# Order of work in two FFN passes: where weight splits, gathers, a small load and the combine weights stand

## The edit

Only the FFN's order of work changes. The loop that makes low halves ahead of the gathers ends after eight weights instead of twelve; the other ten are made one after each gather from the third on. ScalarE makes the high halves of weights 6 and 7 ahead of the first shared unit's high half, that of weight 8 after the last shared unit, and those of 9 to 17 one in each iteration of the block loop from `i = 0`; it made them among and after the shared units before, but for the last two. The Exp of the softmax and VectorE's combine weights move from behind the block loop to ahead of it. The router weight is loaded first, and ScalarE waits for it alone, no longer for the bias as well.

```diff
--- before.py
+++ after.py
@@ -30,7 +30,7 @@
 RING = 7
 HOT = NB + 1
 RAW_FIRST = 3
-SPLIT_FIRST = 12
+SPLIT_FIRST = 8
 SLOTS = 8
 PAIRS = SLOTS // 2
 
@@ -224,7 +224,8 @@
         ht_lo = a.sb("ht_lo", [P, 2, P], F32R)
 
         x_loaded = [a.sem(f"x_loaded{b}") for b in range(NT // 2)]
-        small_loaded = a.sem("small_loaded")
+        rw_loaded = a.sem("rw_loaded")
+        bias_loaded = a.sem("bias_loaded")
         w_loaded = [a.sem(f"w_loaded{s}") for s in range(RING)]
         xn_stored = a.sem("xn_stored")
         tri_ones = a.sem("tri_ones")
@@ -289,14 +290,14 @@
                     sp.wait_ge(wlo_ready, q - RING + 1)
                 sp.dma_start(w_raw[:, q % RING, :], w_ffn[q]).then_inc(w_loaded[q % RING], 16)
 
+            sp.dma_start(rw[:].rearrange("p k e -> p (k e)"), w_router).then_inc(rw_loaded, 16)
             if x_in is not None:
                 in_v = x_in.rearrange("(b t p) d -> b p t d", p=P, t=2)
                 for b in range(NT // 2):
                     sp.dma_start(x[:, 2 * b:2 * b + 2, :], in_v[b]).then_inc(x_loaded[b], 16)
-            sp.dma_start(rw[:].rearrange("p k e -> p (k e)"), w_router).then_inc(small_loaded, 16)
             if consts_in is not None:
                 sp.dma_start(consts[:], consts_in[0]).then_inc(consts_in[1], 16)
-            sp.dma_start(bias_b[:], bias.partition_broadcast(P)).then_inc(small_loaded, 16)
+            sp.dma_start(bias_b[:], bias.partition_broadcast(P)).then_inc(bias_loaded, 16)
             for q in range(RING):
                 load_weights(q)
             xn_v = xn_dram.rearrange("(t p) d -> p t d", p=P)
@@ -387,7 +388,7 @@
                     act.wait_ge(down_done, n - 1)
                 act.activation(hid_hi[:, n % 2, :], hid[:, n % 2, :], ACT.Copy).then_inc(hhi_ready, 1)
 
-            act.wait_ge(small_loaded, 32)
+            act.wait_ge(rw_loaded, 16)
             act.activation(rw_parts[:, :, 0, :], rw[:], ACT.Copy).then_inc(rw_hi_ready, 1)
             norm.scalar_first(act)
             norm.scalar(act)
@@ -395,20 +396,18 @@
             for q in range(RAW_FIRST, 6):
                 split_high(q)
             silu_unit(0)
-            split_high(6)
-            split_high(7)
+            for q in range(6, SPLIT_FIRST):
+                split_high(q)
             high_unit(0)
             silu_unit(1)
-            split_high(8)
             high_unit(1)
             silu_unit(2)
-            split_high(9)
             high_unit(2)
-            split_high(10)
             silu_unit(3)
             high_unit(3)
-            for q in range(11, NEXP - 2):
-                split_high(q)
+            act.wait_ge(exp_in, 1)
+            act.activation(prob[:], prob[:], ACT.Exp).then_inc(exp_ready, 1)
+            split_high(SPLIT_FIRST)
 
             def tokens_high(j):
                 act.wait_ge(xt_done, j + 1)
@@ -435,15 +434,12 @@
                     act.wait_ge(y_stored[m % PAIRS], 16 * (m // PAIRS + 1))
                 act.activation(rows[:, SLOTS + j % SLOTS, :], bank[:, 6 + j % 2, 0:D], ACT.Copy).then_inc(y_even, 1)
 
-            late = iter(range(NEXP - 2, NEXP))
+            late = iter(range(SPLIT_FIRST + 1, NEXP))
             for i in range(-2, NB + 1):
                 if i + 2 < NB:
                     tokens_high(i + 2)
                 if 0 <= i + 1 < NB:
                     silu_block(i + 1)
-                if i + 1 == NB:
-                    act.wait_ge(exp_in, 1)
-                    act.activation(prob[:], prob[:], ACT.Exp).then_inc(exp_ready, 1)
                 if 0 <= i < NB:
                     hidden_high(i)
                 if 0 <= i - 1 and (i - 1) % 2 == 0:
@@ -459,7 +455,7 @@
             norm.vector(dve, None if x_in is None else x_loaded)
             if consts_in is not None:
                 dve.wait_ge(consts_in[1], 16)
-            dve.wait_ge(small_loaded, 32)
+            dve.wait_ge(bias_loaded, 16)
 
             def product(n):
                 dve.wait_ge(silu_ready, n + 1)
@@ -556,41 +552,6 @@
             step(dve.tensor_reduce(top[:], logit[:], X, ALU.max))
             dve.tensor_tensor(prob[:], logit[:], over_experts(top[:]), ALU.subtract).then_inc(exp_in, 1)
             add_shared(1)
-
-            def tokens_low(j):
...
-            for i in range(-2, NB + 1):
-                if i + 2 < NB:
-                    tokens_low(i + 2)
...
             dve.wait_ge(exp_ready, 1)
             for k in range(TOPK):
                 last = dve.tensor_tensor(placed[:, k, :, :], pick[:, k, :, :], prob[:], ALU.mult)
@@ -601,6 +562,41 @@
             for k in range(TOPK):
                 last = dve.scalar_tensor_tensor(cw[:, k, :], picked[:, k, :], 0.5, ksum[:], ALU.mult, ALU.mult)
             step(last)
+
+            def tokens_low(j):
...
+            for i in range(-2, NB + 1):
+                if i + 2 < NB:
+                    tokens_low(i + 2)
...
             for t in range(NT):
                 dve.wait_ge(y_gathered[t], 16 * TOPK)
                 dve.scalar_tensor_tensor(x[:, t, :], rows[:, TOPK * t, :], cw[:, 0, t:t + 1], x[:, t, :], ALU.mult, ALU.add)\
```

More of the change, by code:

```diff
@@ L558, in _ @@
             add_shared(1)
+            dve.wait_ge(exp_ready, 1)
+            for k in range(TOPK):
+                last = dve.tensor_tensor(placed[:, k, :, :], pick[:, k, :, :], prob[:], ALU.mult)
+            step(last)
+            step(dve.tensor_reduce(picked[:], placed[:], X, ALU.add))
+            step(dve.tensor_tensor(ksum[:], picked[:, 0, :], picked[:, 1, :], ALU.add))
+            step(dve.reciprocal(ksum[:], ksum[:]))
+            for k in range(TOPK):
+                last = dve.scalar_tensor_tensor(cw[:, k, :], picked[:, k, :], 0.5, ksum[:], ALU.mult, ALU.mult)
+            step(last)
             def tokens_low(j):
@@ L592, in _ @@
                     result_out(i - 1)
[L594 to L603, removed]
             for t in range(NT):
```

## The computation

```python
def ffn(x):                                   # x: 1024 x 256, after layernorm
    logits = x @ router_w.T
    scores = softmax(logits)
    _, idx = top_k(logits + router_bias, 2)
    w = take_along_axis(scores, idx); w = w / w.sum(-1)
    out = shared(x)                           # silu(x @ Su) * (x @ Sg) @ Sd
    for e in range(16):
        out += combine[:, e] * ((silu(x @ Wu[e]) * (x @ Wg[e])) @ Wd[e])
    return out

x = x + 0.5 * ffn(layernorm(x))
x = x + attention(layernorm(x))
x = x + 0.5 * ffn(layernorm(x))
```

## Where the time went without the edit

| what | value |
|---|---|
| median of 3 runs | 848.55 us (845.49 to 850.75) |
| the profiled execution: time, span | 846.65 us, 844.9 us |
| mean granted TensorE clock | 0.897 |
| busy share PE, DVE, ACT, POOL | 79%, 66%, 50%, 50% |
| GpSimd: low splits (L339) | 36 of 1,845 ns, 66.1 us |
| GpSimd: block gathers (L345) | 62 of 954 ns, 59.1 us |

### Its profile

The page is one execution under the profiler, slowest core; times in us unless marked ns, Lnnn a source line. Parts: engine busy times, 40 slices in busy tenths (PEclk is TensorE's granted clock), DMA queues, the critical chain, the costliest instruction groups (busy, mean ns, idle before and its releaser), DMA issues. The chain is left out here.

```text
span 844.9 us, 13853 instructions
## 1 busy us (share of the span) xinstructions
PE 666.8 (79%) x3978; PEld 591.5 (70%) x3978; DVE 561.1 (66%) x1297; ACT 422.1 (50%) x959; POOL 419.3 (50%) x397
## 2 busy tenths in 40 slices
PE   2867960679989989969979978997998994776950
PEld 1666950458879879859869876887887983666950
DVE  6663753868757767765786783876876767753743
ACT  2344640557737646635665563674764552244640
POOL 4548725455635535535275272463462324458715
PEclk9988985779989999979999988999998996768985
DMA  6513753352032032030230220203202005413754
GB/s 225 181 55 77 187 118 90 125 125 63 1 88 63 2 88 63 2 92 9 55 77 13 62 67 25 63 1 88 63 1 63 1 1 192 158 57 85 178 121 137
DMA packets 37540, 66.78 MB, mean 79 GB/s; under 512 B 6160, under 2 KB 18320, under 8 KB 37328
## 3 DMA queue, kind: packets, MB, share of 16 engines
q1 hardware_dynamic: 32944, 53.43, 21.9%
q0 software_dynamic: 4512, 12.33, 7.2%
HBM read 37.68 MB, written 11.27 MB: 58 GB/s over the span
## 5 line engine op out<-in xcount | busy, mean ns | idle before, releaser
L1108 POOL TENSOR_SCALAR at_probs<-at_probs,at_inv 128x128 f32<-128x128 f32 (+7 forms) x128 | 95.7, 748 | 265.2 <-DVE at_inv L1306 265.2
L1163 ACT ACTIVATE at_probs<-at_S,at_low 128x128 f32<-128x128 f32 (+7 forms) x128 | 95.1, 743 | 59.0 <-DVE at_low L1300 58.6
L1460 PE MATMUL at_TR<-all_consts,at_probs 128*128 128x128 f32 x576 | 92.0, 291 | 37.1 <-DVE at_pt L1311 33.4
L1311 DVE TENSOR_TENSOR at_pt<-at_TR,at_pt 128x512 fp32r<-128x512 f32 (+1 forms) x192 | 101.1, 552 | 19.2 <-ACT at_pt L1172 17.3
L1300 DVE CUSTOM_DVE_ANT_0 at_S<-at_S,at_mask 128x128 f32<-128x128 f32 (+7 forms) x128 | 96.9, 757 | 16.0 <-PE at_S L1429 12.1
L1460 PEld LDWEIGHTS at_TR<-all_consts,at_probs 128*128 128x128 f32 x576 | 72.3, 150 | 47.2 <-DVE at_pt L1311 34.3
L1172 ACT ACTIVATE at_pt<-at_TR 128x512 fp32r<-128x512 f32 (+1 forms) x192 | 87.5, 489 | 35.5 <-PE at_TR L1460 34.9
L339 POOL TENSOR_TENSOR f_w_lo<-f_w_raw,f_w_hi 128x768 fp32r<-128x768 f32 x36 | 66.1, 1845 | 47.2 <-ACT f_w_hi L377 46.5
L1427 PE MATMUL at_S<-at_qk 128*128 128x512 f32 (+1 forms) x192 | 74.0, 385 | 5.7 <-issue 5.7
L1427 PE MATMUL at_M<-at_pt,at_v 128*128 128x512 f32 x192 | 68.2, 355 | 0.9 <-DVE at_pt L1311 0.9
L1428 PE MATMUL at_S<-at_qk 128*128 128x512 f32 (+1 forms) x192 | 67.9, 354 | 0.0
(11 more groups left out here) (200 smaller groups left out, 1999.9 us busy)
## 6 DMA issues: line engine op xcount, KB each, us to landing
at_qk<-at_rot SPq DMA_DIRECT2D x120, 128.0 KB, 2.4
f_w_raw<-in_w_ffn SPq DMA_DIRECT2D x36, 384.0 KB, 4.2
y_dram<-f_rows SPq DMA_DIRECT2D x30, 256.0 KB, 3.1
at_raw_qk<-in_w_qk SPq DMA_DIRECT2D x9, 512.0 KB, 4.7
xn_dram<-f_rows SPq DMA_DIRECT2D x4, 512.0 KB, 3.1
at_raw_vo<-in_w_v SPq DMA_DIRECT2D x8, 256.0 KB, 2.7
at_raw_vo<-in_w_o SPq DMA_DIRECT2D x8, 256.0 KB, 4.1
all_x<-in_x SPq DMA_DIRECT2D x4, 256.0 KB, 3.6
```

Of the source, the lines that this page charges most:

```text
L1108: pool.tensor_scalar(row, row, inv[:, i % 4:i % 4 + 1], 1.0, ALU.mult, ALU.mult)\
L1163: act.activation(probs_of(i, n), scores_of(i, n), ACT.Exp, bias=low[:, i % 4:i % 4 + 1], scale=-1.0, accum_out=total[:, i % 4:i % 4 + 1]). ...
L1311: dve.tensor_tensor(pt_cells(LO, i // QT, kt0, n, i % QT), TR[:, (BATCH[i] + c) % 2, 0:n, :], pt_cells(HI, i // QT, kt0, n, i % QT).bitcas ...
L1460: last = pe.transpose(TR[:, (BATCH[i] + c) % 2, k, :], row[:, (kt0 + k) * P:(kt0 + k + 1) * P], ident[:])
```

## A guess before measuring

GpSimd bounded the early blocks at about 3.0 us each; after, a loop at 4 us. Block 13 18.5 us late, less about 1.5 and 1 to 3: about +15 us a pass, +30 in all, 878 us, 862 to 892.

## On the chip

The kernel now needs 2.9% more time.

The kernel became slower: 871.59 us (median of 4, 868.73 to 876.16) against 847.40 us, a ratio of 1.0286 (95% interval 1.0228 to 1.0344), or 24 us. The profiled execution took 872.63 us with a span of 870.8 us, 25.9 us more than before; mean granted clock 0.874 against 0.897.

What follows compares the result with a forecast made beforehand.

Steps and rivals of the forecast that it cites:

- the start of the blocks: Combine weights ahead of VectorE's first low half of tokens, two products alone 3.4 us; VectorE estimated free at 761.
- The loop: Gather j waits, through GpSimd's low split and ScalarE's high split, for gather j-2: 8 us per two gathers, 4 per block.
- block 13's entry: Block 13 entering TensorE in the second pass: forecast at 804.5 after gather 12 at 800, 18.5 us late.
- the earlier router load: ScalarE's first work no longer waits for the bias load: 1 to 3 us given back a pass.
- The step that failed: Pricing of the combine weights on VectorE ahead of the first low half: two products alone 3.4 us.
- The end: Exp with its table load gone from the end of the pass: about 1.5 us given back.
- The strongest way to not slower: ScalarE keeps ahead of GpSimd, 3 us per block, block 13 near 788, savings cancel: 847 us; within 1% 0.05, faster 0.03.

## Afterwards

### Why the prediction was right, and where its terms were off

**The main cause.** The loss is a loop through program order, as forecast. GpSimd issued each of gathers 4 to 12 behind the low half of one more weight; the high half that this needs stood in ScalarE's block loop, behind the tokens of the block two gathers earlier. So the gathers came at the pace of a round trip, 4.25 us each from gather 4 to gather 12 (34.0 us) where the kernel before needed 16.9 us. With the old order of the splits put back and all else of the change kept, the kernel took 841.1 us instead of 871.6; with the new order of the splits alone, 878.9 us; with GpSimd's new order kept and seven of ScalarE's ten late high halves made ahead of the blocks, 828.1 us. Undoing ScalarE's half alone is thus enough to remove the loss.

**The direction and the size.** About 15 us a pass and 30 in all was forecast; 14.2 and 14.3 us were measured in the two passes of the profiled execution, less 2.6 us of attention, and 24 us by the medians. The mechanism was the forecast one, but that the size of a pass came out so near is in part luck: the start of the blocks was put 5 to 7 us too late, and the time from there to block 13 about 4 us too short.

**The loop.** It was put at 8 us per two gathers, added up from rows of single steps; four rounds took 34.0 us, 8.5 us each. In the first round gather to TensorE took 3.4 us instead of 2.9, ScalarE's iteration 2.5 us instead of 2.3; the low half was right at 1.8 us. From gather 12 to block 13's entry 4.5 us were allowed, and 6.6 us passed: block 12 came in 3.7 us after its gather, and block 13 followed it only 2.8 us later. Block 13 entered 15.0 us late in the pass, where 18.5 us less the 1 to 3 us of the earlier router load were forecast.

**The start of the blocks was mis-sized.** The combine weights ahead of the first block were to delay it by 3 us, with 1 to 3 us given back by the earlier router load. The blocks began 4.9 us earlier. The step that failed priced two products of the combine weights at 3.4 us, from two products of the same shape in the kernel before that ran while GpSimd was splitting; in the second pass after the change those of the combine weights took 0.48 us, with no split beside them after the first 0.1 us, and all of the combine weights 1.7 us. Added to that, the earlier router load gave 1.4 us in the second pass, and with fewer splits ahead of the gathers VectorE was held up less (the product pair that took 3.4 us took 1.75). In the run with the splits' order alone changed, the first low half of tokens stands 3.9 us earlier than before; in the run with that order put back, 1.1 us earlier; together about the 4.9 us.

**The end.** The Exp with its table load behind the blocks was put at 1.5 us, and that was right for the step: from ScalarE's last Silu of a pass to its last high half, between which they stood, it took 2.38 us before (813.57 to 815.95) and 1.02 us after (840.38 to 841.40), 1.4 us less. Block 13 to the end became only 0.7 us shorter (58.3 us instead of 59.0), since the rest of that stretch took 0.7 us longer in this execution; why is open.

**The strongest way to not slower** that was named, ScalarE keeping ahead of GpSimd so that 3 us per block set the pace, didn't come about in this kernel, but it is what the run with the high halves ahead made: 3.06 us per gather. It was put at 847 us; the run took 828. That sum left out that the early gathers and splits then also run while the shared expert is on TensorE: gather 12 went out 69.9 us into the second pass, against 78.4 us before the change.

### What to carry to other kernels

Where a producer on one engine is fed by a step that stands in another engine's consumer loop, write down the loop: what item j waits for, which earlier item that waits for, and the round trip between them. Where each engine takes its work in program order, the pace can be no faster than that round trip divided by the distance in items, here 8.5 us over two, whatever the engines' busy shares say. Work put off to fill gaps must have its inputs made ahead of the loop that it gates: making most of the high halves ahead of the block loop, on ScalarE alone, turned a loss of 24 us into a gain of 18.

### What the runs showed of the hardware

A VectorE operation with two operands in SBUF waited out a GpSimd split that had begun before it. Shown is the subtraction of 128x128 that makes the Exp's input, in the second pass. The timeline before (engine, line, tile), GpSimd's split and VectorE's subtraction:

```profile
751.72 2.02 POOL L339 TENSOR_TENSOR f_w_lo<-f_w_raw,f_w_hi 128x768 fp32r<-128x768 f32 x1 [4.84 <-ACT f_w_hi L377]
...
752.27 1.62 DVE L557 TENSOR_TENSOR f_prob<-f_logit,f_top 128x128 f32<-128x128 f32 x1
```

The timeline after, the same subtraction with GpSimd idle:

```profile
759.79 0.29 DVE L553 TENSOR_TENSOR f_prob<-f_logit,f_top 128x128 f32<-128x128 f32 x1
```

0.29 us alone; 1.62 us beside the split, and it ends 0.15 us after the split does. The Trainium skill, "SBUF — State Buffer", section "Who interferes with whom", says that a VectorE instruction with two SBUF inputs contends with a GpSimd instruction that reads SBUF, and calls what the two share an exclusive lock. This trace agrees, with those numbers; in the first pass before the change the subtraction took 1.63 us beside a split, and again ended 0.15 us after it.

With the high halves ahead of the blocks even a sum of 128x8 took 2.22 us in the first pass. VectorE's timeline and GpSimd's, of that run:

```profile
54.71 2.22 DVE L564 TENSOR_TENSOR f_ksum<-f_picked 128x8 f32<-128x8 f32 x1
```

```profile
54.02 1.04 POOL L346 DMA_INDIRECT f_rows<-xn_dram,f_sources  x1
55.08 1.81 POOL L340 TENSOR_TENSOR f_w_lo<-f_w_raw,f_w_hi 128x768 fp32r<-128x768 f32 x1
```

It is shown as begun while GpSimd was still issuing a gather, 0.37 us ahead of the split, and it ended only with the split. The issue of a gather alone did not hold it up: in the changed kernel, second pass, the same sum took 0.17 us wholly within one (763.20 to 764.27 us), with no split behind it before 770.01 us. VectorE's timeline:

```profile
763.93 0.17 DVE L560 TENSOR_TENSOR f_ksum<-f_picked 128x8 f32<-128x8 f32 x1
```

Why the sum did not end in the 0.37 us before the split began is open.
